# A feed-forward tail put in a fixed order along the chain to the second sequence's gates

**Profiler page.** The page is one execution under the profiler, slowest core; times in us unless marked ns, Lnnn a source line. Parts: engine busy times, 40 slices in busy tenths (PEclk is TensorE's granted clock), DMA queues, the critical chain, the costliest instruction groups (busy, mean ns, idle before and its releaser), DMA issues.

```text
span 239.4 us, 6407 instructions; the slowest of 8 cores (237.7 to 239.4 us)
## 1 busy us (share of the span) xinstructions
PE 222.5 (93%) x2605; PEld 120.1 (50%) x2605; DVE 184.8 (77%) x317; ACT 139.2 (58%) x251; POOL 177.4 (74%) x179
## 2 busy tenths in 40 slices
PE   8899997999999999999999899999998987999794
PEld 2333443655556565656655455565554555444341
DVE  4599485999899798979888998999897344357453
ACT  2765464766877476667646655875544565249330
POOL 5378554989898789879899988787778683275471
PEclk9999999999999999999999999999999999799999
DMA  6820010101101000000000000000000000000011
GB/s 130 257 99 3 8 39 2 49 5 42 37 10 47 3 22 3 3 1 3 3 0 4 3 0 3 0 3 4 0 3 3 0 3 3 0 1 0 0 47 45
DMA packets 4349, 5.31 MB, mean 22 GB/s; under 512 B 864, under 2 KB 2528, under 8 KB 4320
## 3 DMA queue, kind: packets, MB, share of 16 engines
q1 hardware_dynamic: 3760, 4.75, 7.2%
q10 hardware_dynamic: 560, 0.15, 0.3%
HBM read 4.35 MB, written 0.52 MB: 20 GB/s over the span
## 4 chain that ended last, share of the span: by engine, by line
PE 70%; DVE 21%; ACT 4%; issue 3%; DVEq 0%; ACTq 0%
PE ps_s L863 15%; DVE mx L585 7%; PE ps_o L855 6%; PE ps_o L856 5%; PE ps_o L857 5%; PE ps_m L784 5%; PE ps_z L824 4%; PE ps_m L788 4%; PE ps_m L785 4%; PE ps_m L906 3%; PE ps_o L954 3%; DVE mx L595 2%; DVE k_lo L568 2%; PE ps_s L788 2%; PE ps_s L784 2%
## 5 line engine op out<-in xcount | busy, mean ns | idle before, releaser
L332 POOL TENSOR_TENSOR p_lo<-p 128x512 bf16<-128x512 f32 x126 | 133.8, 1085 | 31.1 <-ACT p L440 31.0
L440 ACT ACTIVATE p<-ps_s 128x512 f32<-128x512 f32 x128 | 70.1, 594 | 60.4 <-PE ps_s L863 34.9
L585 DVE TENSOR_REDUCE mx<-ps_z 128x2 f32<-128x1024 f32 x60 | 73.0, 1217 | 9.1 <-PE ps_z L824 8.8
L855 PE MATMUL ps_o<-vt,p 128*128 128x65 bf16 x512 | 56.5, 193 | 0.4 <-DVE o_sb L606 0.2
L856 PE MATMUL ps_o<-vt,p 128*128 128x64 bf16 x512 | 56.4, 195 | 0.0
L855 PEld LDWEIGHTS ps_o<-vt,p 128*128 128x128 bf16 x512 | 47.5, 97 | 16.9 <-issue 6.1
L857 PE MATMUL ps_o<-vt,p_lo 128*128 128x65 bf16 x512 | 56.0, 192 | 0.0
L856 PEld LDWEIGHTS ps_o<-vt,p 128*128 128x128 bf16 x512 | 47.7, 97 | 5.7
L857 PEld LDWEIGHTS ps_o<-vt,p_lo 128*128 128x128 bf16 x512 | 47.8, 99 | 0.0
L863 PE MATMUL ps_s<-q_hi,kt 64*128 64x512 bf16 x128 | 26.5, 387 | 1.1 <-ACT p L440 0.7
L863 PE MATMUL ps_s<-q_lo,kt 64*128 64x512 bf16 x128 | 25.8, 376 | 0.0
(11 more groups left out here) (170 smaller groups left out, 380.3 us busy)
## 6 DMA issues: line engine op xcount, KB each, us to landing
w<-w SPq DMA_DIRECT2D x12, 256.0 KB, 5.3
x1T<-yT SPq DMA_DIRECT2D x1, 512.0 KB, 9.2
outT<-o_st SPq DMA_DIRECT2D x4, 128.0 KB, 1.8
mrows<-mrow SPq DMA_DIRECT2D x30, 1.0 KB
y_tok<-y SPq DMA_DIRECT2D x1, 256.0 KB, 9.5
y_tok<-y ACTq DMA_DIRECT2D x1, 128.0 KB, 2.5
y_tok<-y SPq DMA_DIRECT2D x1, 128.0 KB, 2.8
w<-w SPq DMA_DIRECT2D x1, 128.0 KB, 2.2
```

The lines of the kernel that those rows point to most:

```text
L332: nc.gpsimd.tensor_tensor(p_lo[:, h, kc, :], p32[:, h, kc, :], p_hi(h, kc), ALU.subtract).then_inc(S["plo_ok"], 1)
L440: act.activation(p32[:, h, kc, :], ps_s[:, s % 2, :], ACT.Exp, scale=SCALE).then_inc(S["exp_ok"], 1)
L585: nc.vector.tensor_reduce(mx[:, x % 2, :, t], ps_z[:, :, :], AX.X, ALU.max).then_inc(S["max_ok"], 1)
L855: mm(d, ph, vh, start=(kc == 0 and t == 0), stop=False, skip_group_check=True)
```

**Old kernel.**

| what | value |
|---|---|
| time, median of 3 runs | 241.82 us (241.22 to 242.33) |
| time of the profiled execution | 241.38 us |
| span of its slowest core (core 4) | 239.4 us, mean granted clock 0.991 |
| spans of the seven other cores | 237.7 to 238.3 us, granted clock 0.997 to 1.000 |
| busy, PE / VectorE / ScalarE / GpSimd | 93% / 77% / 58% / 74% of the span |
| last work item of the chain of waits ahead of the output's DMA | VectorE's o_st, at 236.33 us |

**Reference program.**

```python
def layer(y):                                    # (16, 512, 128)
    n = layernorm(y)
    q, k, v = n @ Wq.T + bq, n @ Wk.T + bk, n @ Wv.T + bv      # 16 heads of 64
    p = softmax(q @ k.T / 8)                     # per head, 512 x 512
    x = y + (p @ v) @ Wo.T + bo
    m = layernorm(x)
    shared = sum(gelu(m @ U.T) @ D.T)            # 2 experts of 64
    probs = softmax(m @ router.T)                # 16 experts
    gate = probs where among the top 4, else 0
    routed = sum(gate[e] * gelu(m @ U[e].T) @ D[e].T)
    return x + shared + routed
```

**Modification.** The loops of the tail become a written-out order on each engine. `up(0)` and `up(1)` move into the last head pair (places 10 and 16) and use the score bank `ps_z`; `up(2)`, `up(3)` and `up(4)` come before the last output product. The gelu tile has 6 buffers instead of 3. The last output product uses another bank than the one its operand was transposed in, and starts when the high part is there, waiting for the low part only before its third product. The norm of the second sequence is made by VectorE from mean and reciprocal deviation, not by ScalarE from a scale and a shift. VectorE takes the low parts of chunks 15 and 17 (before: 17 alone), GpSimd the others. The last up, `up(17)`, is issued before `down(13)` (before: after `down(14)`).

```diff
--- before.py
+++ after.py
...
-TAIL_PE = dict(turn=3, turn_ln=7, route=8)
-TAIL_DVE = dict(acc=1, stats=3, norm=5, ln_lo=6, diff=7, gates=8, gate_lo=9, result=12)
-TAIL_ACT = dict(o_hi=0, ln=5, ln_hi=6, rexp=8, gate_hi=9)
...
 DVE_P_LO = (5, 7)
-TAIL_POOL = dict(rstd=3)
+PE_LAST_UP = {10: 0, 16: 1}
...
     EARLY = 4
+    RING = 6
+    DVE_LO = (15, 17)
...
         a_lo = sb("a_lo", [P, 3, N], BF16)
-        gl = sb("gl", [P, 3, N], F32)
+        gl = sb("gl", [P, RING, N], F32)
...
             x1_turned x1_ok logits diff_ok rexp_ok gate_chain gates_ok
-            gT gTh_ok gTl_ok up gelu gbc act_ok al_ok last_lo down out_ok stored""".split()
+            gT gTh_ok gTl_ok up gelu gbc act_ok al_ok al_dve down out_ok stored""".split()
...
         def act_tile(k):
-            return (gl if k % CH == 0 else a32)[:, k % 3, :]
+            return gl[:, k % RING, :] if k % CH == 0 else a32[:, k % 3, :]
+        def wo_bank(x):
+            return ps_m[:, x == X - 1, :]
+        def up_bank(k):
+            return (ps_z if k < 2 else ps_s)[:, k % 2, :]
...
-            for k in range(K_ALL - 1):
+            def chunk_lo(k):
                 pool.wait_ge(*act_ready(k))
+                if k >= 3:
+                    pool.wait_ge(S["down"], k - 2)
                 nc.gpsimd.tensor_tensor(a_lo[:, k % 3, :], act_tile(k), act_hi(k), ALU.subtract).then_inc(S["al_ok"], 1)
-                if k == TAIL_POOL["rstd"]:
-                    rstd_of(3)
+            for k in range(3):
+                chunk_lo(k)
+            rstd_of(3)
+            for k in range(3, K_ALL):
+                if k not in DVE_LO:
+                    chunk_lo(k)
...
                 act.wait_ge(S["up"], k + 1)
-                if k >= 3:
-                    act.wait_ge(S["al_ok"], k - 2)
-                act.activation(gl[:, k % 3, :], ps_s[:, k % 2, :], ACT.Gelu).then_inc(S["gelu"], 1)
-            for k in range(K_ALL):
+                if k >= RING:
+                    act.wait_ge(S["down"], k - RING + 1)
+                act.activation(gl[:, k % RING, :], up_bank(k), ACT.Gelu).then_inc(S["gelu"], 1)
+            for k in range(3):
                 gelu(k)
-                if k == TAIL_ACT["o_hi"]:
-                    o_hi(X - 1)
-                if k == TAIL_ACT["ln"]:
-                    ln_norm(3, ps_m[:, 1, :].rearrange("p (t d) -> p t d", d=D))
-                if k == TAIL_ACT["ln_hi"]:
-                    xT_hi(3)
-                if k == TAIL_ACT["rexp"]:
-                    route_exp(1)
-                if k == TAIL_ACT["gate_hi"]:
-                    gate_hi(1)
+            o_hi(X - 1)
+            for k in range(3, 8):
+                gelu(k)
+            xT_hi(3)
+            gelu(8)
+            route_exp(1)
+            gelu(9)
+            gelu(10)
+            gate_hi(1)
+            for k in range(11, K_ALL):
+                gelu(k)
...
                 else:
-                    nc.vector.tensor_tensor(dst, ps_m[:, 0, :], dst, ALU.add).then_inc(S["acc_ok"], 1)
+                    nc.vector.tensor_tensor(dst, wo_bank(x), dst, ALU.add).then_inc(S["acc_ok"], 1)
...
-            turned = ps_m[:, 1, :].rearrange("p (t d) -> p t d", d=D)
+            turned = ps_m[:, 0, :].rearrange("p (t d) -> p t d", d=D)
...
                 b, c = divmod(k, CH)
-                if c > 0:
-                    dve.wait_ge(S["gelu"], k + 1)
-                    i = b * RC + c - 1
-                    dve.wait_ge(S["gbc"], i + 1)
-                    nc.vector.tensor_tensor(a32[:, k % 3, :], gl[:, k % 3, :], ps_o[:, i % 2, :], ALU.mult).then_inc(S["act_ok"], 1)
-                if k == K_ALL - 1:
-                    dve.wait_ge(*act_ready(k))
-                    nc.vector.tensor_tensor(a_lo[:, k % 3, :], act_tile(k), act_hi(k), ALU.subtract).then_inc(S["last_lo"], 1)
+                i = b * RC + c - 1
+                dve.wait_ge(S["gelu"], k + 1)
+                dve.wait_ge(S["gbc"], i + 1)
+                if k >= 3:
+                    dve.wait_ge(S["down"], k - 2)
+                nc.vector.tensor_tensor(a32[:, k % 3, :], gl[:, k % RING, :], ps_o[:, i % 2, :], ALU.mult).then_inc(S["act_ok"], 1)
+            def chunk_lo(k):
+                dve.wait_ge(*act_ready(k))
+                nc.vector.tensor_tensor(a_lo[:, k % 3, :], act_tile(k), act_hi(k), ALU.subtract).then_inc(S["al_dve"], 1)
...
                 normalise(LAST, part)
-            for k in range(K_ALL):
+            def norm_x1():
+                dve.wait_ge(S["rstd_ok"], 4)
+                dve.wait_ge(S["xT"], 3)
+                for t in range(NB):
+                    nc.vector.tensor_scalar(xn[:, t, :], turned[:, t, :], ln[:, 0, t:t + 1], ln[:, 2, t:t + 1],
+                                            ALU.subtract, ALU.mult).then_inc(S["xn_dve"], 1)
+            o_lo(LAST)
+            activate(1)
+            add_wo(LAST)
+            activate(2)
+            dve.wait_ge(S["x1_turned"], 2)
+            for part in range(3):
+                ln_stats(3, turned, part)
+            activate(3)
+            activate(4)
+            norm_x1()
+            activate(5)
+            activate(6)
+            ln_lo(3)
+            activate(7)
+            route_diff(1)
+            for part in range(5):
+                route_gates(1, part)
+            activate(8)
+            gate_lo(1)
+            activate(10)
+            activate(11)
+            activate(12)
+            result(0)
+            for k in range(13, K_ALL):
                 activate(k)
-                if k == 0:
-                    o_lo(LAST)
-                if k == TAIL_DVE["acc"]:
-                    add_wo(LAST)
-                if k == TAIL_DVE["stats"]:
-                    dve.wait_ge(S["x1_turned"], 2)
-                    for part in range(3):
-                        ln_stats(3, turned, part)
-                if k == TAIL_DVE["norm"]:
-                    ln_shift(3)
-                if k == TAIL_DVE["ln_lo"]:
-                    ln_lo(3)
-                if k == TAIL_DVE["diff"]:
-                    route_diff(1)
-                if k == TAIL_DVE["gates"]:
-                    for part in range(5):
-                        route_gates(1, part)
-                if k == TAIL_DVE["gate_lo"]:
-                    gate_lo(1)
-                if k == TAIL_DVE["result"]:
-                    result(0)
+                if k in DVE_LO:
+                    chunk_lo(k)
...
             def turn_ln(n):
-                pe.wait_ge(S["xn_ok"], n + 1)
+                if n < 3:
+                    pe.wait_ge(S["xn_ok"], n + 1)
                 for t in range(NB):
+                    if n == 3:
+                        pe.wait_ge(S["xn_dve"], 3 + t)
...
             def out_proj(x):
-                pe.wait_ge(S["oTl_ok"], x + 1)
+                pe.wait_ge(*((S["oTh_ok"], X) if x == X - 1 else (S["oTl_ok"], x + 1)))
...
                     wait_weights(c)
-                    ins = three(ps_m[:, 0, :], w_hi[:, c, :], w_lo[:, c, :], oT_hi[:, j % 2, :], oT_lo[:, j % 2, :],
-                                start=j == first, stop=j == x)
+                    ins = three(wo_bank(x), w_hi[:, c, :], w_lo[:, c, :], oT_hi[:, j % 2, :], oT_lo[:, j % 2, :],
+                                (S["oTl_ok"], X) if x == X - 1 else None, start=j == first, stop=j == x)
...
                 for t in range(NB):
-                    ins = tr(ps_m[:, 1, t * P:(t + 1) * P], x1T[:, b, t * P:(t + 1) * P], ident[:, :])
+                    ins = tr(ps_m[:, 1 - b, t * P:(t + 1) * P], x1T[:, b, t * P:(t + 1) * P], ident[:, :])
...
+            LAST = X - 1
...
+            def up(k):
+                b, c = divmod(k, CH)
+                if k < 2:
+                    pe.wait_ge(S["max_ok"], (X - 1) * NB)
+                elif k < 4:
+                    pe.wait_ge(S["exp_ok"], 8 * LAST + 5 + k)
+                else:
+                    pe.wait_ge(S["gelu"], k - 1)
+                if c == 0:
+                    pe.wait_ge(S["xT_lo_ok"], B + b + 1)
+                wu = AT[("u", c)]
+                three(up_bank(k), w_hi[:, wu, :], w_lo[:, wu, :], nT_hi[:, B + b, :], nT_lo[:, B + b, :]).then_inc(S["up"], 1)
...
                         pv_chunk(8 * x + s - 4)
+                    if x == LAST and at in PE_LAST_UP:
+                        up(PE_LAST_UP[at])
...
                         weigh_bias()
-            LAST = X - 1
-            def up(k):
-                b, c = divmod(k, CH)
-                if k >= 2:
-                    pe.wait_ge(S["gelu"], k - 1)
-                wu = AT[("u", c)]
-                three(ps_s[:, k % 2, :], w_hi[:, wu, :], w_lo[:, wu, :], nT_hi[:, B + b, :], nT_lo[:, B + b, :]).then_inc(S["up"], 1)
...
+            def lo_ready(k):
+                n = sum(j < k for j in DVE_LO)
+                return (S["al_dve"], n + 1) if k in DVE_LO else (S["al_ok"], k + 1 - n)
...
                 three(d, w_hi[:, wd, :], w_lo[:, wd, :], act_hi(k), a_lo[:, k % 3, :],
```

(80 more changed lines are left out.)

**Predicted.** TensorE, busy nearly without a break from about 204 us, sets the end: 3.0 + 0.4 - 0.6 - 0.5 = 2.3 us, plus 0.9 us from the clock, sum 3.2 us, giving 238.6 us, range 236.8 to 240.6.

**Outcome.** Run time went down by 1.3%.

The changed kernel takes 238.5 us (median of 4 runs, 237.43 to 238.8), the kernel before 241.52 us beside it (4 runs, 240.3 to 242.33). The ratio is 0.9874 with a 95% interval of 0.9835 to 0.9913: 3.0 us faster.

What follows compares the result with a forecast made beforehand.

Steps and rivals of the forecast that it cites:

- Filling the gaps around the last transpose of o and the last output product: Tail: up(3) fills 0.7 of 1.0 us before the transpose; two spreads and up(4) fill 0.8 us before the product.
- Filling the gap while the second gates are split: Tail: up(11), down(7), up(12), down(8), 2.8 us of work, cover the split and win its 1.5 us of idle time.
- The output product on its high part in another bank: Last output product: starting on its high part pulls the chain to the gates forward by about 0.4 us.
- up(0) and up(1) in the last pair: 1.4 us of work leaves the tail; 0.4 us is absorbed in the last pair, the rest lengthens that pair.
- New waits: Tail: about 0.6 us lost at the last chunks and 0.5 us to waits in the fixed order.
- The fixed order: Tail: with a fixed order TensorE may wait for turn_ln and turn_gates, costing 0.5 us.
- the norm's transpose: turn_ln in the tail: TensorE may wait there; with turn_gates 0.5 us in all.
- The clock: Core 4, just behind the idle stretch: low clock cost about 1.7 us; filled gaps return half, 0.9 us.

**Why the prediction was right, and which of its terms were off.**

The prediction said 238.6 us, faster, and 238.5 us was measured. The main cause is what it named: TensorE's idle time in the tail is filled with independent work, and a low clock that follows that idle time is gone. The tail is measured here from ScalarE's first write of the first sequence's gates in the last head pair to the end of the last addition. An undisturbed core takes 43.24 us for it instead of 45.73, 2.49 us less; the rest of the 3.0 us is the clock, less some spread of the cores. That the sum comes within 0.1 us is in part luck: what was won and what new waits cost were both put too low.

The next table shows where TensorE lost time in the tail, on core 5 in both profiles. A loss is worked out from the timeline: the distance between two starts, less what it is where nothing waits (0.22 us behind a matmul of 512 columns, 0.11 behind a transpose, 0.03 behind one of attention's products with v). The other work is the same, so the losses add up to the tail's difference by construction; what they tell is where it lies.

| loss of TensorE, us | before | after |
|---|---|---|
| in the last pair | 1.54 | 0.92 |
| ahead of the last transpose of o | 1.19 | 0.54 |
| ahead of the last output product | 0.93 | 0 |
| inside down(3), for GpSimd's low part | 0 | 0.36 |
| ahead of up(11), for a gelu | 0.45 | 0 |
| ahead of the gates' transpose | 0 | 0.49 |
| while the second gates are split | 1.62 | 0 |
| in the last four chunks | 0.27 | 1.21 |
| sum | 6.00 | 3.52 |

- **Filling the gaps around the last transpose of o and the last output product (right).** The prediction filled 0.7 of 1.0 us and all of 0.8 us. TensorE's wait for o_sb fell from 1.0 to 0.4 us and that for oT_lo went away. With up(3), two spreads and up(4) put back behind the last output product, the changed kernel took 1.72 us more on an undisturbed core, and 241.09 us in all, ratio 0.9994 (0.9974 to 1.0015) to the kernel before.
- **Filling the gap while the second gates are split (right in size, incomplete in its reason).** The prediction counted the whole 1.5 us as won because four blocks of 0.7 us cover the split. With those blocks moved ahead of the gates' transpose the changed kernel took 1.53 us more. But filling this gap alone is worth nothing: with down(9) put there in the kernel before, the wait fell from 1.5 to 0.8 us and the tail by only 0.04 us, since down(9) had until then covered the next latency, the 2.4 us from the spread gates over VectorE's product and GpSimd's low part to the matmul that uses it. The changed order covers both: four blocks ahead of the spreads, and down(9), up(13) and up(14) behind them. It has these blocks because the gates come 3.2 us earlier (26.96 us behind the start of the tail instead of 30.17), with one up and two downs fewer ahead of them.
- **The gap ahead of up(11) (overlooked).** The kernel before also lost 0.45 us there, waiting for ScalarE's gelu; in the changed kernel this wait is gone. Which part removed it, the earlier ups or the gelu tile's six buffers, no run shows.
- **The output product on its high part in another bank, 0.4 us earlier for the chain (not a gain by itself).** The prediction gave it no term of its own. With the product waiting for the low part and behind down(0), the tail took 43.31 us instead of 43.24.
- **up(0) and up(1) in the last pair (term too small).** The prediction let 0.4 us of 1.4 be absorbed. With the two blocks behind the pair the tail took 0.67 us more, so 0.67 us of their 1.3 us are absorbed. The pair grew by 1.21 us, but the stretch behind it fell by 0.59 us: before, TensorE waited 0.4 us near the end of the pair for the low part of the previous pair's o, and did that pair's output product only behind the last exponential. Now the two ups fill this wait and the product is done inside the pair.
- **New waits (terms too small).** The prediction took 0.6 us at the end and 0.5 us for the fixed order. By the table the last four chunks lost 0.94 us more than before: chunks 14 and 15, each with a spread, took 1.03 and 1.29 us instead of the 0.9 us assumed, and chunk 16 took 1.35 us even without a spread, 0.66 us of them lost to GpSimd's low part. The fixed order cost 0.85 us: 0.49 us ahead of the gates' transpose, and 0.36 us in down(3), whose low part GpSimd begins at 210.88 us, behind a step of the second norm that this order puts ahead of it (from 209.91 us, 1.01 us long). At the norm's transpose, which the prediction also feared, nothing waits.
- **The clock (right in size; its cause is shown, its half is not what happened).** The prediction expected 0.9 us, half of core 4's 1.7 us, with half of the low clock staying. In the kernel before matmuls of 512 columns started 0.43 us apart instead of 0.22 there: the granted clock was at 1.2 GHz for most of a 4 us window (mean 0.57), right after a stretch of 4 us in which TensorE was busy for 2.21. With six unused matmuls in the first two gaps, and nothing else changed, no core lost its clock, and the kernel took 240.53 us instead of 241.4 (ratio 0.9967, 0.9954 to 0.9981): 0.9 us, on unchanged work. In the changed kernel too no core was below 0.996 in any of its four executions. So the low clock went away whole, and it is worth only half of its 1.7 us since other cores, which start late, are then the slowest, and since it was missing in 6 of 19 executions anyhow. The Trainium skill's page "TensorE: Matmul & The Clock Gate" (section "A second HAM failure mode: psum-queue depth-cycling") says of another kernel, with matmuls of 512 columns, that short idle times between groups of matmuls came often enough to make the clock swing between its two levels. Here too short waits sufficed, of 1.0 and 0.8 us, but there were two of them and the clock fell once.

In sum 4.3 us were won on an undisturbed core where the prediction had 3.4, and 1.8 us lost where it had 1.1: 2.5 us net instead of 2.3. The norm made by VectorE, the gelu tile's six buffers and the choice of low parts for VectorE were not undone alone.

The sum to the whole time does not close exactly: 2.49 us and 0.9 us make 3.4, and 3.0 was measured. In the profile of the changed kernel the slowest core, 5, begins its last pair 1.3 us later than the median core (191.1 against 189.8 us), ahead of all that the change touches in the tail. This spread is there from the kernel's first part on. The same exponential starts at 24.31 us on core 4, the earliest, at 26.17 us on core 5 and at 24.9 us on the median core:

```profile
24.31 0.60 ACT L452 ACTIVATE p<-ps_s 128x512 f32<-128x512 f32 x1 [1.46 <-PE ps_s L1006]
26.17 0.60 ACT L452 ACTIVATE p<-ps_s 128x512 f32<-128x512 f32 x1 [1.46 <-PE ps_s L1006]
```

With the output product late, whose tail is 0.07 us longer, the kernel took 238.0 us on cores that lay closer together, 0.6 us at the start of the last pair instead of 1.9.

**What to carry to other kernels.**

When the busiest engine waits inside a chain of small steps, count the independent blocks and all latencies that follow each other, not the longest wait: a block moved over one wait opens the next unless another stands behind it. To see what a wait costs, take the distance between the starts of the matmuls around it, less the usual one: here each wait cost about 0.16 us more than its row shows. Earlier links of the chain helped here in that they left more of these blocks behind the link. And look at the slowest core's clock right after the gaps: filling them can pay on that core a second time.

**What the runs showed of the hardware.**

Two waits of 1.0 and 0.8 us within about 3 us, in a kernel whose TensorE is 93% busy, took the clock of single cores to 1.2 GHz (mean 0.57 over 4 us) and cost them 1.7 us, in 13 of 19 executions on one core or two, and in all 13 executions of another series on one to five. The other cores ran the same instructions, with the same waits, at full clock; what picks the core no run shows. With the waits a little differently placed (1.0 and 0.7 us, 0.84 us busy in the last 2) it was one to six cores of eight. Six matmuls whose results nobody reads, 1.3 us of TensorE's time, kept the clock up in all nine executions and left the tail at 45.73 us. Otherwise the cores repeat the tail to 0.03 us, so a difference of 0.07 us between two kernels can be read from one profile of each, while the time of the slowest core can't tell them apart.
